# Scores and half an output projection ahead of the context in each attention head

**Profiler page.** One profiled execution on the slowest core, in us unless ns is written; L12 is line 12 of the kernel. 1 busy time (PEld: TensorE's weight loads), 2 busy tenths in 40 slices (PEclk: granted clock), 3 DMA queues, 4 the chain that ended last, 5 costly groups with the idle time before them and its releaser, 6 DMA issues.

```text
span 614.4 us, 10479 instructions
## 1 busy us (share of the span) xinstructions
PE 570.6 (93%) x3580; PEld 498.4 (81%) x3580; DVE 440.8 (72%) x831; ACT 379.4 (62%) x884; POOL 431.8 (70%) x364
## 2 busy tenths in 40 slices
PE   7799899999999999989989898789999999999995
PEld 4748788988989889889888776678888888888884
DVE  3748989999989799898989978755454533544445
ACT  4779789968778687777896936165453332323223
POOL 3915967685788859974564897568887787676763
PEclk9879999999999999999999997999999999999998
DMA  6043165654756766666383564245553344343421
GB/s 245 1 113 103 47 168 124 147 126 115 178 126 147 173 140 156 147 135 154 79 222 81 139 158 134 87 148 165 160 162 99 112 124 122 109 107 100 116 66 68
DMA packets 40265, 78.40 MB, mean 128 GB/s; under 512 B 4532, under 2 KB 13116, under 8 KB 40092
## 3 DMA queue, kind: packets, MB, share of 16 engines
q1 hardware_dynamic: 34864, 60.11, 34.5%
q0 software_dynamic: 4736, 16.78, 14.1%
q10 hardware_dynamic: 620, 0.94, 0.7%
HBM read 58.94 MB, written 2.10 MB: 99 GB/s over the span
## 4 chain that ended last, share of the span: by engine, by line
PE 49%; DVE 20%; ACT 15%; issue 7%; POOL 5%; DMA 3%; SPq 0%; ACTq 0%; POOLq 0%; DVEq 0%
PE ring L1530 12%; PE ring L1531 11%; PE ring L1532 11%; DVE state L1183 6%; PE acc L1532 4%; PE acc L1531 4%; PE acc L1530 4%; DVE stage L1191 3%; ACT prob L806 3%; DVE pT_lo L1127 2%; ACT prob L815 2%; ACT prob L804 2%; DVE z_lo L1127 2%; ACT prob L813 2%; POOL dbu L488 1%
## 5 line engine op out<-in xcount | busy, mean ns | idle before, releaser
L1409 DVE TENSOR_TENSOR over_v_hi<-over_pT_hi,ring 128x512 f32<-128x512 f32 x54 | 37.0, 684 | 85.7 <-PE ring L1532 76.4
L521 POOL TENSOR_TENSOR dbu<-dtu,bc 128x1024 f32<-128x1024 f32 x32 | 82.5, 2579 | 19.7 <-DVE state L1183 18.6
L1530 PE MATMUL ring<-xT_hi,wqk_hi 128*128 128x512 f32 x208 | 85.1, 409 | 5.6 <-DVE over_v_hi L1409 2.7
L1531 PE MATMUL ring<-xT_lo,wqk_hi 128*128 128x512 f32 x208 | 83.0, 399 | 0.0
L1532 PE MATMUL ring<-xT_hi,wqk_lo 128*128 128x512 f32 x208 | 82.7, 398 | 0.0
L1009 ACT ACTIVATE over_pT_hi<-ring 128x512 f32<-128x512 f32 x56 | 33.4, 598 | 79.2 <-PE ring L1532 75.8
L1183 DVE TENSOR_TENSOR_SCAN state<-da,dbu 128x1024 f32<-128x1024 f32 x31 | 77.3, 2494 | 0.8 <-ACT da L821 0.8
L1429 DVE TENSOR_TENSOR over_v_hi<-over_v_hi,over_v_lo 128x512 f32<-128x512 f32 x54 | 59.9, 1112 | 21.4 <-DMA over_v_lo<-w_blocks 16.0
L1530 PE MATMUL ring<-xT_hi,over_u 128*128 128x512 f32 x140 | 55.7, 398 | 4.2 <-DVE v_lo L1127 1.7
L1191 DVE TENSOR_TENSOR stage<-state,bc 128x1024 f32<-128x1024 f32 x32 | 58.0, 1814 | 0.1
L681 POOL TENSOR_TENSOR q_lo<-over_v_hi,q_hi 128x512 fp32r<-128x512 f32 x28 | 37.5, 1350 | 28.9 <-ACT q_hi L1016 27.6
(11 more groups left out here) (232 smaller groups left out, 1988.3 us busy)
## 6 DMA issues: line engine op xcount, KB each, us to landing
bc<-bc_dram SPq DMA_DIRECT2D x64, 256.0 KB, 4.5
y<-stage POOLq DMA_DIRECT2D x31, 512.0 KB, 6.9
over_v_lo<-w_blocks SPq DMA_DIRECT2D x16, 512.0 KB
over_v_lo<-w_blocks SPq DMA_DIRECT2D x22, 256.0 KB
wqk_raw<-in_wqk SPq DMA_DIRECT2D x18, 256.0 KB, 4.3
wv_raw<-in_wf SPq DMA_DIRECT2D x14, 256.0 KB, 3.0
wqk_raw<-in_wf SPq DMA_DIRECT2D x14, 256.0 KB, 2.6
dt<-in_wf SPq DMA_DIRECT2D x12, 256.0 KB, 2.9
```

Source lines behind the costliest of these rows:

```text
L521: pool.tensor_tensor(dbu[:, s % 2, :].rearrange("p (m t) -> p m t", t=CH), dtu[:, :, half * CH:(half + 1) * CH], b_all[:, s, :].unsqueeze( ...
L1409: dve.tensor_tensor(hid[:, s], silu_g[:, s], bank(3 + 2 * c), ALU.mult).then_inc(hid_d, 1)
L1530: pe.matmul(dst, lhs[0], rhs[0], start=start and n == 0, stop=False, skip_group_check=True)
L1531: pe.matmul(dst, lhs[0], rhs[1], start=False, stop=False, skip_group_check=True)
```

**Timings so far.**

| | us |
|---|---|
| median of 3 runs | 616.92 (615.92 to 619.54) |
| profiled execution | 616.37 |
| its span | 614.4 |
| TensorE busy / VectorE busy / ScalarE busy / GpSimd busy | 570.6 / 440.8 / 379.4 / 431.8 |
| from 140 to 300 us: TensorE / VectorE busy, of 160 | 153.98 / 144.1 |
| TensorE's waits from 60 to 380 us: for z_lo / for pT_lo / for normalised probabilities / for q_lo | 5.6 / 4.3 / 2.5 / 1.4 |
| chain that ended last: TensorE / VectorE / ScalarE | 49% / 20% / 15% |

**Reference program.**

```python
q = einsum('bsd,hed->bhse', x, W_Q)   # k and v alike
scores = einsum('bhse,bhme->bhsm', q, k) * scale
scores = where(causal, -1e9, scores)
pattern = softmax(scores)
z = einsum('bhsm,bhme->bhse', pattern, v)      # the context
out = einsum('bhse,hde->bsd', z, W_O)
...
# the scan, run on VectorE under the heads: state = state * dA + (d * u) * b ; y += state * c
```

**Change tried.** On the ring, the scores' four units now stand ahead of the context's two. TensorE's order in a head becomes q, transposes, k, second half of the previous output projection, scores, context, first half of the output projection; in heads 13 and 14 the previous projection stays behind q. ScalarE makes three of the four exponential groups, drains the first half of z, makes the fourth, and drains the second. VectorE masks the four scores, makes a product with c (times_c), and then drains z_lo. GpSimd makes the second dbu of a head before it waits, and waits for the first score instead of the first transpose before it splits the next output weight.

```diff
@@ -57,7 +57,7 @@
...
 LEAD = 392
 LAST_TILES, LAST_NORMS = ((0, 2), (2, 4), (4, 6), (6, 8)), ((0, 4), (4, 6), (6, 8))
-Q_U, P_U, K_U, Z_U, S_U, V_U = 0, 2, 6, 8, 10, 28
+Q_U, P_U, K_U, S_U, Z_U, V_U = 0, 2, 6, 8, 12, 28
 PRE_HI, PAIR_HI, HALF_HI = 8, 24, 10
 
...
@@ -552,7 +552,8 @@
...
 
             def past_turn(p, i):
-                pool.wait_ge(filled, PRE_UNITS + PAIR_UNITS * p + HALF_UNITS * i + P_U + 1)
+                unit = S_U if 2 * p + i < 13 else P_U
+                pool.wait_ge(filled, PRE_UNITS + PAIR_UNITS * p + HALF_UNITS * i + unit + 1)
 
             def whole_head(p, i, first):
...
@@ -572,12 +573,13 @@
...
                 if not first:
                     add_y(s, 0, 2 * a - 2)
+                if not first:
+                    make_dbu(s + 1, 0, loads, 2 * a + 1)
                 past_turn(p, i)
                 split_wo(a + 1, 1 - i)
...
                     split_wv(p + 1, 0)
                 if not first:
-                    make_dbu(s + 1, 0, loads, 2 * a + 1)
                     add_y(s + 1, 0, 2 * a - 1)
                 if a == 6:
...
@@ -614,6 +616,8 @@
...
                     split_gate_up(3, False)
                 elif a != 9:
+                    if a < 13:
+                        scan_parts(2 * a + 1)
                     past_turn(p, i)
                     if a == 14:
...
@@ -629,7 +633,8 @@
...
                 if a == 15:
                     split_down(1, True)
-                scan_parts(2 * a + 1)
+                if a == 9 or a > 12:
+                    scan_parts(2 * a + 1)
                 if a == 10:
                     split_wv(7, WV_SLOT[7])
...
@@ -703,9 +708,9 @@
...
             make_dbu(2, 0, 32, 2)
             add_y(0, 0, 0)
+            make_dbu(3, 0, 32, 3)
             past_turn(0, 1)
             split_wo(2, 0)
-            make_dbu(3, 0, 32, 3)
             add_y(1, 0, 1)
             for p in range(1, LOOPED):
...
@@ -875,7 +880,7 @@
...
                     nxt = not (last and i == 1)
                     if last and i == 1:
-                        pt, z = P_U - 2, Z_U - 4
+                        pt, z = P_U - 2, Z_U - 8
                     else:
                         pt, z = P_U, Z_U
...
@@ -914,8 +919,15 @@
...
                     elif not first:
                         make_da(0, 0, j + 1, j + 1)
-                    for c in range(NC):
-                        hi_qk(z_hi, gb + z + c, base + z + c, c, 1.0)
+                    if nxt:
+                        scored = PRE_ATTN + PAIR_UNITS * p + HALF_UNITS * i + S_U
+                        exps(scored, 0, 3)
+                        hi_qk(z_hi, gb + z, base + z, 0, 1.0)
+                        exps(scored, 3, BATCH)
+                        hi_qk(z_hi, gb + z + 1, base + z + 1, 1, 1.0)
+                    else:
+                        for c in range(NC):
+                            hi_qk(z_hi, gb + z + c, base + z + c, c, 1.0)
                     if a == 0:
                         soft_square(0, 2)
...
@@ -933,7 +945,6 @@
...
                         norm2(0)
                     if nxt:
-                        exps(PRE_ATTN + PAIR_UNITS * p + HALF_UNITS * i + S_U)
                         if a == 13:
                             norm1_x1(0)
...
@@ -1220,7 +1231,7 @@
...
                     loads = 32 * (p + i)
                     nxt = not (last and i == 1)
-                    pt, z, hp, hz = (P_U, Z_U, 2, 8) if nxt else (P_U - 2, Z_U - 4, 0, 4)
+                    pt, z, hp, hz = (P_U, Z_U, 2, 8) if nxt else (P_U - 2, Z_U - 8, 0, 4)
                     if nxt:
                         for c in range(NC):
...
@@ -1248,9 +1259,6 @@
...
                     if a == 13:
                         stats(0, 0, out_proj)
-                        for c in range(NC):
-                            lo_qk(z_lo, z_hi, gb + z + c, hbase + hz + c, c)
-                        norm_shift(0, 0)
                     elif a == 14:
                         norm_shift(0, 1)
...
@@ -1259,19 +1267,21 @@
...
                     if not first and nxt:
                         scan(1, j + 1)
-                    if a != 13:
-                        for c in range(NC):
-                            lo_qk(z_lo, z_hi, gb + z + c, hbase + hz + c, c)
                     if nxt:
                         for b in range(BATCH):
                             mask_scores(b, gb + S_U + b, base + S_U + b + 1)
+                        if a == 13:
+                            norm_shift(0, 0)
+                        if not first:
+                            times_c(s + 1, j + 1, loads)
+                    for c in range(NC):
+                        lo_qk(z_lo, z_hi, gb + z + c, hbase + hz + c, c)
                     if a == 15:
                         route_top(0)
...
                         times_c(s + 1, j + 1, loads)
                     elif not first:
-                        times_c(s + 1, j + 1, loads)
                         if i == 1:
                             row_inverses(2 * p + i + 1)
...
@@ -1652,7 +1662,7 @@
...
                     before = PRE_ATTN + PAIR_UNITS * p + HALF_UNITS * i - 3
                     nxt = not (last and i == 1)
-                    pt, z = (P_U, Z_U) if nxt else (P_U - 2, Z_U - 4)
+                    pt, z = (P_U, Z_U) if nxt else (P_U - 2, Z_U - 8)
                     here, half = slots_of(a, i) if tail else ((i, i), None)
                     prev, half_prev = slots_of(a - 1, 1 - i) if tail else ((1 - i, 1 - i), None)
...
@@ -1663,7 +1673,9 @@
...
                             pe.wait_ge(bank_read, before + Q_U + c)
                             proj(gb + Q_U + c, ahead[c], 0, c, c if half_next is None else half_next)
-                    if not (first and i == 0):
+                    late = nxt and a < 13
+                    if not (first and i == 0) and not late:
+                        pe.wait_ge(bank_read, before + 4 * i - 1)
                         out_projection(prev, 1 if half_prev is None else half_prev, 1, tail and a == 13)
                     if tail and a == 14:
...
@@ -1681,16 +1693,17 @@
...
                             pe.wait_ge(bank_read, before + K_U + c)
                             proj(gb + K_U + c, ahead[c], 1, c, c if half_next is None else half_next)
+                        if late and not (first and i == 0):
+                            out_projection(prev, 1 if half_prev is None else half_prev, 1, False)
+                        for b in range(BATCH):
+                            pe.wait_ge(bank_read, before + K_U + 4 + b // 2)
+                            scores(gb + S_U + b, b)
                     for c in range(NC):
                         pe.wait_ge(bank_read, before + z + c if nxt else before + pt + 2 * c + 5)
                         context(gb + z + c, i, c, half is not None)
-                    if nxt:
-                        for b in range(BATCH):
-                            pe.wait_ge(bank_read, before + S_U + b)
-                            scores(gb + S_U + b, b)
-                    else:
+                    if not nxt:
                         gate_up(0, 0)
-                        pe.wait_ge(bank_read, before + z + 5)
+                    pe.wait_ge(bank_read, before + z + (4 if nxt else 5))
                     if first and i == 0:
                         pe.wait_ge(acc_set, 1)
...
```

**Effect.** The kernel now needs 5.1% more time.

The changed kernel took 647.99 us (646.11 to 649.26), the kernel before 615.92 us in the same comparison: a ratio of 1.051, 95% interval 1.0477 to 1.0544. That is some 32 us slower. The profiled execution's span grew from 614.4 to 644.2 us; the number of matmuls is the same.

The account below looks back on a forecast made before the run. It took TensorE, busy 96% of the time in the sixteen heads, as the bound; 1.2 us net loss per head, some 15 us in 13 heads less a little for overlapping waits, gave 630 us, range 617 to 641.

Parts of the forecast that it names:

- The direction: Whole kernel: slower by over 0.5% given 0.78, within 0.5% 0.08, faster by over 0.5% 0.14.
- the mechanism: Heads: z drains behind exps, masks and product delay the output projection; q's drains lose 1.43 us of cover before the transposes.
- The masks start 1.2 us earlier.: VectorE, after the scan: scores no longer wait for z_lo, so masks start at 191.2 instead of 192.4, some 1.2 us earlier.
- the lead: VectorE's masks: their start some 1.2 us earlier, predicted to be lost because the next q comes 1.0 to 1.7 us later.
- The projection starts 2.4 to 3.1 us later, 1.43 given back, so q is 1.0 to 1.7 us later.: TensorE behind the context: late z delays the projection 2.4 to 3.1 us; the moved half returns 1.43, delaying q 1.0 to 1.7.
- Behind q the turn costs about 0.6 us more, partly waits that were there before.: TensorE's probability transposes: third and fourth wait for q_hi (0.6 us) and q_lo (0.69), 0.7 covered; about 0.6 us more.
- 1.2 us per head net; in 13 heads some 15 us.: Sum over the heads: net loss of 1.2 us each, some 15 us in 13 heads, less a little for overlapping waits.
- the parts as predicted: Per head: q 1.0 to 1.7 us later, plus about 0.6 us more at the transposes behind q.

**Why the prediction was wrong in size.**

The forecast was slower, 630 us with a range to 641; it came to 648. The direction and the mechanism held; the loss forecast was half of the one measured.

**Main cause.** Once the scores stand ahead of the context, nothing stands between the context and the half output projection that reads it, and z reaches that projection late: its high part waits on ScalarE behind three groups of exponentials, its low part on VectorE behind four masks and a product of the scan. TensorE waited 14.2 us for z_lo at the projection, where nothing waited for it there before. With only the scores' move in (the half projection put back) the kernel is as slow, 650.5 us. With both z drains taken earlier it falls from 648.0 to 635.8 us; with VectorE's drain alone taken earlier nothing comes back (652.4 us), since ScalarE's is the one that comes last. That is some 12 of the 32 us shown by an experiment, the largest single part; the rest is spread as below.

**"The masks start 1.2 us earlier."** Right: 2.2 us from the start of the scan instead of 3.4. It was also right that this would not help in sum. But the lead was not lost altogether: with the half projection back behind q, the turn (from the transposes of the probabilities to the next k) fell to 1.77 us in heads without values, below the 2.44 of before.

**"The projection starts 2.4 to 3.1 us later, 1.43 given back, so q is 1.0 to 1.7 us later."** Right. From the end of k to the projection it was 8.6 us instead of 6.2, so 2.4 later and 1.0 net. The cause given (z behind exponentials, masks and product) is what the drain experiments show.

**"Behind q the turn costs about 0.6 us more, partly waits that were there before."** The 0.6 is right: the turn took 2.04 us for 1.66 behind the values and 3.19 for 2.44 in the other heads, or 0.57 more in the mean. But it all came on top; none of it was a wait that was there before.

**"1.2 us per head net; in 13 heads some 15 us."** This is the step that failed, in two ways. First the per-head term: the parts as predicted add to 1.6 to 2.3 us, and I had written them down to 1.2 for an overlap that the rows don't have. Heads 4 to 7 cost 1.6 us each (42.4 for 39.2 a pair). Second, what was not in the sum:

- The last heads, 13 to 15, cost 6.4 us (50.2 us for 43.8). The scores moved in heads 13 and 14 too, and the 13 heads of the sum left them out. Here a layer norm's statistics stand ahead of the masks on VectorE. Putting heads 13 and 14 back to the old order, in the kernel with z drained early, gave 43.8 us again.
- TensorE's clock. A wait of 1.6 us for z_lo was followed by 3.4 us at half clock, in which one projection and one q took 1.5 us more than in other heads. Two early stretches at half clock made two k projections 5.07 and 4.44 us instead of 2.85, so 3.8 us. These three places together make about 5.3 us; the fourth stretch lies in the last heads and is part of their 6.4. That the waits drew the half clock is what the order in the trace suggests; no run tested it, and the kernel with only the half projection moved, where no projection waits for z_lo, had three such stretches as well.

So the span's 29.8 us add up: heads 1 to 12 cost 23.9 us, of which 5.3 are half clock, and the other 18.6 are 1.55 us a head; heads 13 to 15 cost 6.4, and the rest of the kernel 0.4 less.

**The half projection's place.** In the kernel before, moving it alone costs some 8 to 11 us (625.5 us; 628.2 with GpSimd's old order). The turn's waits for q_lo grow from 1.4 to 8.2 us, as q's drains and the probabilities lose their cover. In heads 4 to 7 this was paid back, as the scores no longer waited for z_lo; the net loss lay in heads 1 to 3, where half clock made 3.8 of the 4.2 us, and in heads 8 to 11 (5.0 us). With the scores moved too it costs nothing more (648.0 against 650.5 us). So the two parts do not add: their separate losses make more than the whole.

**Open.** Heads 1 to 3 still lose 4 us with z drained early (68.7 us for 64.7). In the trace 2.2 of them are a k projection at half clock and 3.2 longer turns, less 1.8 on the way from k to the projection and for the half projection behind q; no run separates these. Heads 8 to 11 lose 5 us with the half projection alone moved when heads 4 to 7 lose none. TensorE there waits 2.4 us for v_lo and 1.8 us for a weight that GpSimd splits, neither of which it did before; with GpSimd's old order the second wait is gone and the loss is not, and why VectorE comes late to v_lo was not taken apart.

**What to carry to other kernels.**

When a producer is moved next to its consumer, count the drains between them as TensorE's wait, on every engine that takes part: each drain's place in its engine's order decides, and moving the one on the engine that is not last gave nothing here. If the parts of a forecast add up to more than the number written, the difference needs a row of its own. Count every head in which the order changes. Look also at the heads that differ from the steady ones (here the last three, with a layer norm among the masks), since a new order meets other work there.

**What was not expected of the hardware.**

TensorE fell to half its clock (0.50 granted, 1.2 GHz) after a wait of 1.61 us between two otherwise busy stretches, while waits of 1.03 us in nearly every head before and after it drew no fall. The length of that one wait does not explain it. In the kernel before, where the clock stayed at 1.00 from 50 to 345 us, TensorE waited 1.67 us between two busy stretches and kept its full clock:

```profile
320.15 0.47 PE L1530 MATMUL ring<-xT_hi,over_u 128*128 128x512 f32 x1 [1.67 <-DVE v_lo L1127]
```

What else has to come together for the fall, these runs do not show.
